# One step for a job's ups and gelus, and a reordered first front, in a chain of window attention, MLP and Fourier blocks

### What is the reference?

```python
h = layernorm(x, n1_w, n1_b); win = window_partition(h, 14)       # N = 196 tokens of a window
q, k, v = split(win @ qkv_w + qkv_b)                              # 12 heads of 16 channels
attn = (q * 16 ** -0.5) @ k.T + rel_h(q) + rel_w(q)               # relative positions by q
out = softmax(attn) @ v
x = x + window_unpartition(out @ proj_w + proj_b)
x = x + gelu(layernorm(x, n2_w, n2_b) @ lin1_w + lin1_b) @ lin2_w + lin2_b
```

### What was edited?

The ups and gelus of a job are put into one step (21) instead of three (19, 22, 25); the transpose of y moves from step 17 to 19, the downs from 28, 31, 32, 34 to 25, 28, 31, 33, the statistics of job m+2 from 21, 23, 25 to 18, 19, 23, and the list of bank uses is reordered to match. In the first front VectorE normalises x instead of GpSimd; the copy of the class rows and that of the static keys on VectorE come later, as does ScalarE's copy of the static keys; the values are computed ahead of the relative positions; the relative positions of quad 2 are computed among the first eight scores; SP sends the padding keys of quad 0 after quad 1's operands, and those of quads 1 and 2 at the end; the statistics of job 1 are taken after the eight row maxima. On GpSimd the sums of q for job 1 come before the projection's bias is added to jobs 0 and 1. No instruction is added or removed but the loads and the one-element instructions of `warm`, and four normalising instructions change their engine.

```diff
--- before.py
+++ after.py
@@ -53,10 +53,10 @@
 BT_AT = ((10, 13), (15, 20))
 O_AT = 8
 PROJ_AT = 11
-Y_AT = 17
-UP_AT = (19, 22, 25)
-DOWN_AT = (28, 31, 32, 34)
-STATS_AT = (21, 23, 25)
+Y_AT = 19
+UP_AT = 21
+DOWN_AT = (25, 28, 31, 33)
+STATS_AT = (18, 19, 23)
 NEXT_LAYER_AT = 26
 BIAS_ORDER = ("h a w", "w h a")
 V_TILES = ((0, 2), (1, 3), (4,), (5,))
@@ -97,7 +97,7 @@
         if 0 <= n < JOBS:
             uses.extend((n, use) for use in wanted.split())
 
-    add(0, "x0 x1 a0 a1 a2 h0 H0 w0 W0 h1 H1 w1 W1 v0 v1")
+    add(0, "x0 x1 a0 a1 a2 v0 v1 h0 H0 w0 W0 h1 H1 w1 W1")
     for m in range(JOBS + 1):
         if m < JOBS:
             add(m, "v2 v3")
@@ -108,11 +108,10 @@
         add(m + 1, "h0 H0")
         add(m - 1, "o0 o1")
         add(m + 1, "w0 W0 h1 H1 w1")
+        add(m, "z0")
         add(m - 1, "y0 y1")
-        add(m, "z0")
-        add(m - 1, "u0 u1")
         add(m + 1, "W1")
-        add(m - 1, "u2 u3 u4 u5 d0")
+        add(m - 1, "u0 u1 u2 u3 u4 u5 d0")
         add(m, "z1")
         add(m - 1, "d1 d2 d3")
         add(m + 1, "v0 v1")
@@ -363,8 +362,21 @@
             load_x(1)
             sp.wait_ge(cls_done, 1)
             load(q_aug[CLASS:CLASS + 6, :, :].bitcast(F32), cls_r[:, :].bitcast(F32).unsqueeze(1).to_broadcast([6, NH, TOK]), cls_in)
-            for j in range(QUADS):
-                send(0, j)
+            send_queries(0, 0)
+            send_keys(0, 0)
+            for axis in range(2):
+                send_bias(0, 0, axis)
+            send_queries(0, 1)
+            send_keys(0, 1)
+            for axis in range(2):
+                send_bias(0, 1, axis)
+            send_pads(0, 0)
+            send_queries(0, 2)
+            send_keys(0, 2)
+            for axis in range(2):
+                send_bias(0, 2, axis)
+            for j in (1, 2):
+                send_pads(0, j)
             for p in (2, 3):
                 load_x(p)
             load_proj_bias(0)
@@ -440,18 +452,18 @@
                     .then_inc(S["xb"], 1)
 
             rsqrt(0, 1)
-            normalise(0)
             sum_q(0, 0)
             sum_q(0, 1)
             rsqrt(1, 1)
             normalise(1)
-            add_proj_bias(0)
-            add_proj_bias(1)
             for m in range(JOBS + 1):
                 more, past = m + 1 < JOBS, m >= 1
                 if more:
                     sum_q(m + 1, 0)
                     sum_q(m + 1, 1)
+                if m == 0:
+                    add_proj_bias(0)
+                    add_proj_bias(1)
                 if past:
                     rsqrt(m - 1, 2)
                     add_down_bias(m - 1)
@@ -621,28 +633,33 @@
 
             for part in range(3):
                 norm_stats(0, part)
+            scale_keys(0)
+            need(dve, "rstd1", 0, 1)
+            for t in range(TILES):
+                last = v.tensor_scalar(xn[:, 0, t, :], x(0)[:, t, :], moments[:, 0, t, 0:1], rstd[:, 0, t:t + 1],
+                                       ALU.subtract, ALU.mult)
+            last.then_inc(S["xn1"], 1)
+            keys_of_pads(0)
+            place_x(0)
             dve.wait_ge(ld_static, LD_STATIC)
             v.tensor_copy(cls_r[:, :], cls[:, :]).then_inc(cls_done, 1)
-            scale_keys(0)
-            place_x(0)
-            keys_of_pads(0)
-            a_low(0, 0)
-            v.tensor_copy(k_aug[64:128, NH // 2:NH, :], k_static[64:128, :].unsqueeze(1).to_broadcast([64, NH // 2, KEYS]))\
-                .then_inc(static, 1)
-            a_low(0, 1)
-            a_low(0, 2)
-            for g in range(2):
-                for a in range(2):
-                    r_low(0, g, a)
-            for part in range(3):
-                norm_stats(1, part)
+            for tile in range(QUADS):
+                a_low(0, tile)
             values_of_pads(0)
             for j in range(2):
                 copy_v(0, j)
+            v.tensor_copy(k_aug[64:128, NH // 2:NH, :], k_static[64:128, :].unsqueeze(1).to_broadcast([64, NH // 2, KEYS]))\
+                .then_inc(static, 1)
+            for a in range(2):
+                r_low(0, 0, a)
             for s in range(LEAD):
                 row_max(s)
+                if s in (3, 7):
+                    r_low(0, 1, s // 4)
                 if s == 4:
                     copy_max(0)
+            for part in range(3):
+                norm_stats(1, part)
             for m in range(JOBS):
                 more, past = m + 1 < JOBS, m >= 1
                 for k in range(STEPS):
@@ -796,21 +813,23 @@
 
             act.wait_ge(preset, PRESETS)
             place_x(0)
-            a_high(0, 0)
-            a_high(0, 1)
+            for tile in range(QUADS):
+                a_high(0, tile)
             act.wait_ge(ld_static, LD_STATIC)
             s.activation(k_aug[64:128, 0:NH // 2, :], k_static[64:128, :].unsqueeze(1).to_broadcast([64, NH // 2, KEYS]), ACT.Copy)\
                 .then_inc(static, 1)
-            a_high(0, 2)
             act.wait_ge(cls_in, 16)
-            for g in range(2):
-                for a in range(2):
-                    copy_rt(0, g, a)
-                    r_high(0, g, a)
+            for a in range(2):
+                copy_rt(0, 0, a)
+                r_high(0, 0, a)
             act.wait_ge(static, 2)
             act.wait_ge(cls_done, 1)
             warm(ACT.Exp)
+            copy_rt(0, 1, 0)
+            r_high(0, 1, 0)
             send_max(0)
+            copy_rt(0, 1, 1)
+            r_high(0, 1, 1)
             for m in range(JOBS):
                 more, past = m + 1 < JOBS, m >= 1
                 for k in range(STEPS):
@@ -825,12 +844,11 @@
                             copy_oT(m - 1)
                         if k == Y_AT:
                             place_y(m - 1)
-                        if k in UP_AT:
+                        if k == UP_AT:
                             warm(ACT.Gelu)
                             act.wait_ge(ld_up[layer(m - 1)], LD_UP)
-                            f = 2 * UP_AT.index(k)
-                            gelu(m - 1, f)
-                            gelu(m - 1, f + 1)
+                            for f in range(MC):
+                                gelu(m - 1, f)
                             warm(ACT.Exp)
                     if more:
                         if k == X_AT:
@@ -1084,13 +1102,16 @@
             pe.wait_ge(S["scaled"], 3)
             project(0, (0, 1))
             project(0, (2,))
-            for g in range(2):
-                for a in range(2):
-                    bias(0, g, a)
-                    transpose_bias(0, g, a)
             values_in(0, 0)
+            for a in range(2):
+                bias(0, 0, a)
+                transpose_bias(0, 0, a)
             for s in range(LEAD):
                 scores(s)
+                if s in (1, 5):
+                    bias(0, 1, s // 4)
+                if s in (3, 7):
+                    transpose_bias(0, 1, s // 4)
             for m in range(JOBS):
                 more, past = m + 1 < JOBS, m >= 1
                 for k in range(STEPS):
@@ -1113,8 +1134,9 @@
                             project_out(m - 1)
                         if k == Y_AT:
                             transpose_y(m - 1)
-                        if k in UP_AT:
-                            up(m - 1, UP_AT.index(k))
+                        if k == UP_AT:
+                            for f in range(MC // 2):
+                                up(m - 1, f)
                         if k in DOWN_AT:
                             down(m - 1, DOWN_AT.index(k))
                     if more:
```

### What does the profiler show before the change?

The page is one execution under the profiler, slowest core; times in us unless marked ns, Lnnn a source line. Parts: engine busy times, 40 slices in busy tenths (PEclk is TensorE's granted clock), DMA queues, the critical chain, the costliest instruction groups (busy, mean ns, idle before and its releaser), DMA issues. The chain is left out here.

```text
span 725.3 us, 14493 instructions
## 1 busy us (share of the span) xinstructions
PE 616.3 (85%) x5512; PEld 442.5 (61%) x5512; DVE 373.2 (51%) x1043; ACT 358.9 (49%) x825; POOL 131.7 (18%) x169
## 2 busy tenths in 40 slices
PE   3685899979997999799889988998898786699996
PEld 1353776648664865577557756675676472676774
DVE  2363575634565566356634763475256212266664
ACT  1522545762577347635753575357434732154453
POOL 3223031130112021301130213021001001223221
PEclk9768999989999999999999999999999999899998
DMA  4246242221122241221134102220220000000000
GB/s 119 79 148 198 89 147 81 66 85 46 55 71 84 81 139 51 96 88 63 48 128 118 64 28 79 86 70 31 70 85 1 2 1 0 1 1 22 23 23 23
DMA packets 35779, 48.80 MB, mean 67 GB/s; under 512 B 7016, under 2 KB 16552, under 8 KB 35710
## 3 DMA queue, kind: packets, MB, share of 16 engines
q1 hardware_dynamic: 35134, 47.67, 20.2%
q10 hardware_dynamic: 576, 0.20, 0.1%
HBM read 8.53 MB, written 1.57 MB: 14 GB/s over the span
## 5 line engine op out<-in xcount | busy, mean ns | idle before, releaser
L755 ACT ACTIVATE PT<-bank 98x392 f32<-98x392 f32 (+1 forms) x288 | 138.3, 486 | 152.3 <-PE bank L1004 149.4
L572 DVE TENSOR_REDUCE neg_max<-bank 98x2 f32<-98x392 f32 x192 | 106.4, 560 | 58.6 <-PE bank L978 35.2
L1004 PE MATMUL bank<-q_aug,k_aug 127*98 127x196 f32 (+1 forms) x672 | 112.7, 261 | 26.4 <-ACT PT L755 26.4
L1004 PEld LDWEIGHTS bank<-q_aug,k_aug 127*98 127x98 f32 (+1 forms) x672 | 88.7, 170 | 31.1 <-ACT PT L755 19.1
L978 PE MATMUL bank<-k_aug,q_aug 126*98 126x196 f32 x384 | 82.5, 298 | 7.2 <-DVE neg_max L572 4.7
L978 PEld LDWEIGHTS bank<-k_aug,q_aug 126*98 126x98 f32 x384 | 52.0, 168 | 44.8 <-issue 27.7
L1069 PE MATMUL bank<-yT,w_up 128*128 128x512 f32 (+1 forms) x192 | 79.0, 664 | 0.1
L570 DVE TENSOR_REDUCE neg_max<-bank 120x1 f32<-120x318 f32 x96 | 44.9, 481 | 50.0 <-PE bank L974 47.9
L1079 PE MATMUL bank<-w_down,hidden 128*128 128x192 f32 x384 | 69.3, 332 | 1.4 <-ACT hidden L783 1.4
L411 POOL TENSOR_TENSOR rstd<-veps,half_pow 128x4 f32<-128x4 f32 x16 | 16.4, 1024 | 275.0 <-DVE veps L475 275.0
L1018 PE MATMUL bank<-PT,v_aug 98*32 98x196 f32 (+1 forms) x1344 | 64.2, 317 | 0.6 <-ACT PT L755 0.6
(11 more groups left out here) (85 smaller groups left out, 895.1 us busy)
## 6 DMA issues: line engine op xcount, KB each, us to landing
q_aug<-st SPq DMA_DIRECT2D x96, 128.0 KB, 2.3
k_aug<-st SPq DMA_DIRECT2D x96, 128.0 KB, 2.6
q_aug<-st_r SPq DMA_DIRECT2D x96, 112.0 KB
x_all<-in_x SPq DMA_DIRECT2D x4, 384.0 KB, 4.0
w_up<-in_up_w SPq DMA_DIRECT2D x4, 384.0 KB, 4.8
out<-y_out SPq DMA_DIRECT2D x4, 384.0 KB, 2.6
k_aug<-st_p SPq DMA_DIRECT2D x24, 49.5 KB, 1.9
w_qkv<-in_qkv_w SPq DMA_DIRECT2D x4, 288.0 KB, 3.5
```

The lines of the kernel that those rows point to most:

```text
L572: ins = v.tensor_reduce(neg_max[0:HALF, U % 4, e:e + 33:32], b[0:HALF, 0:2 * WIN] .rearrange("p (r m) -> p r m", r=2), AX.X, ALU.max, nega ...
L755: s.activation(PT[0:rows, s_ % 8, 0:m], bank[2 + s_ % 2][0:rows, 0:m], ACT.Exp).then_inc(S["exp"], 1)
L1004: last = t_.matmul(b[0:keys, m * k:m * k + m], k_aug[0:NEG + 1, h, c + keys * k:c + keys * k + keys], q_aug[0:NEG + 1, h, c:c + m], start= ...
```

### How long did it take before?

| What | before |
|---|---|
| median of 3 runs | 729.78 us (726.91 to 734.99) |
| the profiled run | 727.21 us, span 725.3 us |
| TensorE busy | 616.3 us, 85% of the span |
| VectorE busy | 373.2 us, 51% |
| ScalarE busy | 358.9 us, 49% |
| GpSimd busy | 131.7 us, 18% |
| mean granted clock of TensorE | 0.952 |
| loads of ScalarE's tables in the attention part | 43 in `warm` |

### What was predicted before the run?

TensorE, busy 85% of the span, was taken as the bound, so only its idling counted. Job -8, job 0 -10, first front +2 and clock -2 gave -18 from 727.2: 709.2, forecast as 710 us, range 698 to 723.

### Did it help?

Run time went down by 3.0%.

The changed kernel took 709.32 us in the median of four runs (704.55 to 716.6), the kernel before 728.35 us (726.46 to 734.99): a ratio of 0.9701, 95% interval 0.9609 to 0.9793. All ratios here compare the means of the runs within 1.5% of the fastest of their kernel, so the run of 716.6 us is not in this one. Built and run again on another chip (label a0), six runs against eleven gave 710.27 and 730.66 us, ratio 0.9722 (0.9675 to 0.9768). The forecast was 710.

What follows compares the result with a forecast made beforehand.

Steps and rivals of the forecast that it cites:

- The job: Jobs 1 to 7: TensorE's waits fall from 5.1 to 4.1 us per job, more in the last two; -8 us.
- The main wait: After the block of ups at step 21: TensorE waits 1.8 us for gelus, table load and first exponential.
- that for `xn`: Before the transposes of y: TensorE waits 1.65 us, 0.8 more than before; 1.05 us in jobs 6 and 7.
- the pair of small waits behind the first: After the block of ups: 0.3 us more behind `copy_o` and about 0.4 us for maxima near step 28.
- The clock: TensorE's half-clock stretches in jobs 1 to 7: denser wait behind the block, third `up`'s gone; -2 us, bounds +12 and -10.
- slower, the clock: Rival: two waits per job each drop the clock, 14 further stretches of 3.4 us, 24 us, total 733; chance 0.08.
- Job 0: Sums ahead of GpSimd's bias adds remove the 7.07 us stall and 3.0 us behind it; -10 us, bounds -7 and -12.
- the slow restart: Job 0 after the stall: slow bias matmuls 0.8, wait for a maximum 1.5, lower clock 0.7; 3.0 us would go.
- The first front: Start of kernel: first score near 35 us, but pads and job 1's late statistics hold it; +2 us, bounds -2 and +5.
- Waits only change place: Rival: jobs keep their length as ScalarE's tail and the y wait make up 4.2 us; 719 us, chance 0.20.
- Every table load on the path: Rival: all 28 removed ScalarE loads, 35.9 us, shorten the kernel and the clock's falls go; 680 to 690, chance 0.09.
- The stall stays: Rival: job 0's stall remains since job 1's `a_high` waits for landed queries and keys; 719 us, chance 0.08.

Runs made afterwards that it cites:

- 1 (order): Kernel before with only GpSimd's order changed: sums of q for job 1 ahead of the projection's bias adds; 723.56 us, 0.9898 of the kernel before.
- 3 (front): Kernel before with only the reordered first front, GpSimd's order and the steps left as before; 725.99 us, 0.9918 of the kernel before.
- 5 (weights later): 1 (order) with layer one's w_up and w_down loads issued after job 1's operands; 724.51 us, 0.9886 of the kernel before.
- 8 (before, filled): Kernel before with unread matmuls: 2, 6 and 7 in steps 21, 25 and 28, 3 before the transposes of y; 722.04 us, 0.9853 of it.
- 2 (steps): Kernel before with only the new steps: one block of ups and gelus, moved y, downs and statistics, bank order; 716.67 us, 0.9788 of it.
- changed, first: First profile of the changed kernel, taken of its longest run: 716.6 us, span 714.8 us.
- changed, second: Second profile of the unaltered changed kernel, from its repeat on another chip; span 710.2 us, repeat's median 710.27 us.
- 4 (filled): Changed kernel plus unread TensorE matmuls, 5 before the transposes of y and 6 in step 24; 699.26 us, 0.9554 of the kernel before.
- 6 (step 24 filled): Changed kernel plus six unread matmuls in step 24 only; 699.17 us, 0.9558 of the kernel before.
- 7 (y earlier): Changed kernel with y normalised in step 17, not 18, and job m+2's statistics in steps 22, 23, 24; 704.68 us, 0.9623 of the kernel before.
- 10 (b1): Changed kernel with y normalised in step 17, later statistics, 4 unread matmuls in step 24 and later layer-one weights; 690.08 us, 0.946 of the kernel before.
- 11 (b2): 10 (b1) with quad 0's pads ahead of quad 1's operands and job 1's statistics ahead of the maxima; 687.45 us, 0.9415 of the kernel before.

### Why was the prediction right, and where its sum was not?

The profiles allow a sum in which the clock stands apart. In jobs 1 to 7, up to the Fourier layers, I add up the stretches at 0.50 and take half of them off (at 1.2 GHz half the time is lost):

| kernel | job 0 | jobs 1 to 7 | at 0.50 | jobs 1 to 7 less half of that |
|---|---|---|---|---|
| before | 55.9 | 517.4 | 30.7 | 502.1 |
| 1 (order) | 52.5 | 517.3 | 30.7 | 501.9 |
| 3 (front) | 51.9 | 517.2 | 30.7 | 501.9 |
| 5 (weights later) | 48.8 | 524.3 | 44.4 | 502.1 |
| 8 (before, filled) | 59.0 | 508.1 | 6.8 | 504.7 |
| 2 (steps) | 56.5 | 507.2 | 37.5 | 488.4 |
| changed, first | 49.4 | 511.4 | 44.4 | 489.2 |
| changed, second | 50.6 | 508.9 | 41.0 | 488.5 |
| 4 (filled) | 49.5 | 494.1 | 6.8 | 490.7 |
| 6 (step 24 filled) | 49.5 | 495.5 | 13.7 | 488.7 |
| 7 (y earlier) | 51.0 | 498.9 | 34.1 | 481.8 |
| 10 (b1) | 47.4 | 487.2 | 10.2 | 482.1 |
| 11 (b2) | 49.1 | 487.8 | 10.2 | 482.7 |

The last column has three levels: 501.9 to 504.7 where the ups lie apart, 488.4 to 490.7 where they lie together, 481.8 to 482.7 where the y wait is gone too. In the kernel before and experiments 1, 3 and 5 these seven jobs have the same instructions: as they stand they differ by 7.1 us, in the last column by 0.2. That bears out the price of half a microsecond for each one at 0.50.

The same sum can be made for every run, profiled or not, from its span and mean clock. As the clock has only these two levels, the span times the mean clock is the span less half of the time at 0.50. It is an estimate, since idle time in a slow stretch is halved with the rest. Here are the means over the runs that the ratios take, each less that of the kernel before on the same chip (there 688.6 to 689.3 us, and 79 to 84 us at 0.50):

| kernel | span times mean clock | time at 0.50 |
|---|---|---|
| 1 (order) | -1.3 | -12.3 |
| 2 (steps) | -13.0 | -4.4 |
| 3 (front) | -0.9 | -10.0 |
| 5 (weights later) | -4.4 | -7.8 |
| changed, again | -16.8 | -6.9 |
| 4 (filled) | -14.3 | -36.1 |
| 6 (step 24 filled) | -15.9 | -33.2 |
| 7 (y earlier) | -21.5 | -12.9 |
| 8 (before, filled) | +1.9 | -25.6 |

A figure here is uncertain by about 1 us in the first column and by 2 to 3 us in the second. Without the clock the three parts add up (-15.2 against -16.8); it is the time at 0.50 that doesn't (-26.7 against -6.9). Experiment 5 gained 3 us on experiment 1 after all, and lost half of it to the clock.

**The job: direction and mechanism right, size too small.** I took 8 us; it was 13 (502.1 to 488.8, the mean of the two profiles; 13.0 over all runs of experiment 2), 1.9 us a job. The waits give the same: 4.0 - 1.6 gained, 1.3 - 0.8 lost. The main wait was worked out at 1.8 us and is 1.6, that for `xn` at 1.65 and is 1.3 (0.8 instead of 1.05 in job 6). What failed is the pair of small waits behind the first, 0.3 us behind `copy_o` and 0.4 us for the maxima: the waits of a job for maxima were 0.9, 0.4 and 0.2 us before and are 1.0, 0.4 and 0.3, so they hardly grew. They were named from durations, without asking whether the queue's other work is already late by then.

**The clock: right as to its place, wrong as to its amount in the profiles.** I took -2 us. The stretches at 0.50 grew by 10 to 14 us, which costs 5 to 7 in these profiles. I had reckoned the wait behind the block denser but counted the removed third `up` higher. Experiments 4 and 6 show that the step 24 wait is what lets the clock fall, and that this costs 1.6% of the kernel (0.972 to 0.956, intervals apart). Over all runs the balance is the other way round: on the repeat's chip the kernel before ran at mean clocks of 0.937 to 0.952, the changed one at 0.944 to 0.956, and the changed one had 6.9 us less at 0.50, a gain of 3.5 us where I took 2. My profile of before has 0.952, the top of that, and a span of 725.3 where these runs have 724.2 to 735.1. So its 30.7 us at 0.50 flatter it, and the loss that the profiles show is not one of the runs. Why the same instructions fall to half clock more often in one run than in another stays open.

By the same sign the rival "slower, the clock" had its mechanism right (new waits do let the clock fall, and for 6.8 us at places) and its size wrong: three to four further stretches of 3.4 us, not fourteen. The Trainium skill, "TensorE: Matmul & The Clock Gate", A second HAM failure mode, describes another kernel in which short idle spells between groups of matmuls suffice to swing the clock. The trace agrees as far as step 24 goes: in experiments 4 and 6, 1.5 us of unread matmuls in each job take the fall behind it away. Not every such spell lets the clock fall: not the y wait of 1.3 us, nor the 1.56 us of job 4 in the second profile.

**Job 0: right that the hole goes whole, wrong that the slow restart goes with it and that nothing takes its place.** I took -10 us, "7.1 + 3.0". Job 0 went from 55.9 us to 49.4 and 50.6, so -5.3 to -6.5. The 7.1 us of the hole are borne out, the 3.0 us of the restart are the step that failed. Half of them was the 1.51 us that TensorE waited for a maximum at 77.61. I put that wait down to the hole, but it is there without the hole too: 1.51 us at 70.36 and 68.07 in the two profiles of the changed kernel, 1.51 at 69.26 in experiment 1, 1.52 at 68.68 in experiment 5. The clock falls near it as it did behind the hole, for 3.4 us from 72.5 in the first profile and for 6.8 us from 67.8 in the second. In job 0 as a whole TensorE worked 3.4 us at 0.50 before, 4.4 in the first profile and 9.7 in the second. With half of this work taken off, job 0 is 54.2 us before, 54.3 and 54.7 in experiments 2 and 8, which keep the hole, and 45.7 to 47.5 in the two profiles and experiments 4, 6 and 7, on the mean 7.7 less. That is the hole, which lasts 7.1, 8.2 and 8.4 us in the three profiles that have it, and nothing more. The 3.0 is a wait that stayed and a clock that got no better.

Something does take the hole's place, but it is small in the changed kernel. The hole had covered the MLP's weights on the DMA engines: two loads of `w_up` (the larger of 384 KB) and two of `w_down` (288 KB each), issued before the hole began or in its first microseconds. With it gone, TensorE comes to the next unit before its maxima have landed: 2.15 us in experiment 1, 0.58 in the first profile of the changed kernel, 0.7 to 1.0 in experiments 4 and 6, none in the second profile, in experiment 7 and in experiment 5, which moves the weights. I had asked who waits for GpSimd's adds, not what SP's transfers do when TensorE arrives 7 us early.

**The first front: right.** I took +2 us (bounds -2 and +5), with the first score at 35, pads landed at 45.6 and x transposed at 53.7. It was 34.67, 45.31 and 52.37 in the first profile, and in the second the pads and x came 3 us earlier than that (42.38 and 49.02); the copy `xT` came 1.5 us later in the first profile and 1.8 us earlier in the second, and 0.2 us earlier in experiment 3. So 0 within 2. That the front's own gain is stopped by the pads and by the late statistics is shown by b2: with both put back in front, their waits (1.42 and 2.25 us in b1) are gone. The copy `xT` comes 5.9 us earlier than in b1 (47.1 against 53.0), but in b1's front TensorE worked 15.4 us at 0.50 and in b2's 8.2, which is 3.6 of the 5.9; the 2.3 left agree with the medians, 2.6 us apart (0.946 to 0.9415, intervals that overlap by a little). Experiment 3 gained 0.8% all the same, in its profile through the hole of job 0, a link that the prediction did not have.

**The other rivals.** "Waits only change place": no, 1.9 us a job went. "Every table load on the path": no; 28 loads fewer are 35.9 us of ScalarE, and experiment 2 gave 2.1%, some 15.6 us. "The stall stays": no, 65.57 without a wait.

So the total of 710 came out because errors of both signs met, and that is luck. In the second profile -2 (front), -5 (job 0), -13 to -14 (jobs), +5 (clock), +0.6 (rest) make the -15.1 us between the spans, against +2, -10, -8 and -2. Over all runs the clock is -3.5 and all else -16.8, where I had -2 and -16: in the 16.8 the jobs are 5 us more than I took, and job 0 and the front together some 4 less.

### What carries over to other kernels?

Before you count a removed stall as gained, list what runs under its cover on every other queue, transfers above all: small DMAs that the next work needs can meet the large ones that used to land in the stall. And before you put a short wait or a slow stretch behind a stall down to it, allow that both may stand there without it, as they did here. Where the clock of TensorE falls behind one recurring wait, try a few unread matmuls in that wait before you reorder anything; here six a job were worth as much as half of the change. And compare kernels by their time at each clock level first, over all runs where you have span and mean clock, since two profiles of the same instructions in seven jobs differed by 7 us, and the profiles alone had the sign of the clock's part wrong.

### What did the runs show of the hardware?

- A wait of 1.56 us in step 24 was followed by 3.4 to 6.8 us at 1.2 GHz in 13 of 14 jobs of the two profiles of the changed kernel; waits of 1.0 us there, in experiment 7, were too. With the place filled (3.20 us busy between 212.4 and 215.8 in experiment 6, where the changed kernel's first profile has 1.79 between 215.8 and 219.2) the clock stayed at 1.00 behind it.
- The same seven jobs, with the same instructions, had 30.7 us at 0.50 in one profile and 44.4 in another (experiments 1 and 5). Runs of the kernel before lie between 723.9 us at a mean clock of 0.947 and 736.5 at 0.937.
- Behind the weights of 288 KB, which took 8.0 us to land in experiment 1, a DMA of some 3 KB from ScalarE's queue, issued at 65.11, was waited for until 71.69, 6.6 us. In experiment 5, without the weights, it was issued at 64.53 and the same score started at 68.78 without a wait.
- A table load takes 1283 ns, 15 times as 43 times, and the next instruction of ScalarE starts 0.01 us after its end.
